# Inverse deviations by logarithm and exponential, a copy moved to ScalarE, and a sum put on a diagonal, in a two-layer attention and expert kernel

## The chip, the cores and the metric

The kernel runs on the 8 cores of one Trainium2 chip. Each core has a matrix engine (PE, with its weight loads shown as PEld), a vector engine (VectorE, DVE in the rows), a scalar engine (ScalarE, ACT), GpSimd (POOL) and a queue engine that starts transfers (SP). Each core computes one of 8 batch entries, with all weights, and the cores exchange nothing. The metric is the device time of the slowest core in microseconds (us). A profiled execution shows a span, from the first to the last instruction of a core, and the time of the whole execution beside it.

## The reference, cut to what matters

For each batch entry, `x` is 128 rows of 256 features, and `ctx` (called `mem` in the kernel) is 128x256 as well. Four residual steps follow one another:

```python
def _layernorm(x, axis=-1, eps=1e-05):
    m = jnp.mean(x, axis=axis, keepdims=True)
    v = jnp.var(x, axis=axis, keepdims=True)
    return (x - m) / jnp.sqrt(v + eps)

x = x + L0_xattn(_layernorm(x), ctx, ...)   # 16 heads over the features, projections, mask
x = x + L0_ffn(_layernorm(x), ...)          # 16 experts of 176 units, top 4, and a shared one of 704
x = x + L1_xattn(_layernorm(x), ctx, mask)  # softmax(h @ ctx.T / 16, masked) @ ctx
x = x + L1_ffn(_layernorm(x), ...)          # 32 experts of 96 units, top 8
return x
```

The second attention is the third step: 128x128 scores over 256 features, a softmax over the 128 rows of `ctx`, and a readout from `ctx`. Four layer norms need four inverse deviations, one per row.

## The kernel before, in words

Each engine runs its own list of instructions in the order in which it is written, and semaphores order the engines among each other. There is no planner; the order is written out by hand. The work has four stages.

The first attention (up to about 38 us) takes the scores of the 16 heads in units on the matrix engine. The first expert stage (7 groups of up to 512 units) and the second one (6 groups) run `experts(first, last, layer)` on the matrix engine: for each group the products with the gate and up weights (`front`, L929), the turning of the gated units (`turn_units`, L939), and the down product (`down`, L950). Weights are split in a high and a low part for these products, the high part on ScalarE (L403), the low part on VectorE and GpSimd (L313), in pieces that the engines' lists carry between their other steps. The rows of the norm go into the expert products without their deviation: the inverse deviation `rstd` is multiplied in by the SiLU (L487) and the router. The rows are held as `hT_hi` (ScalarE, L472) and `hT_lo` (VectorE, L637), both read from the turned sum in `ps_turn`.

Norm `i` (0 to 3) has its moments on VectorE (L536, L537), then `root(i)` on ScalarE (L408, a square root), then `by_deviation(i)` on VectorE (L542, a reciprocal). The square root, the exponential and the SiLU stand in different table sets of ScalarE, and the program loads a set by hand wherever it is needed: ten loads in all (L438, L454, L468, L508, L510, L514, L516, L522, L525, L527).

Between the two expert stages lies the second attention. VectorE adds the experts' result to `x` (L691). The matrix engine turns `x` (`turn(2, x)`, L896), VectorE takes the moments and copies the turned rows to `hT` (L707), and the matrix engine makes the scores (L993). Meanwhile the root, the reciprocal, two scales (L709, L710) and the rows less their mean, `h` (L546), are made. VectorE takes the maximum (L713), ScalarE the exponential with its sum (L518), the matrix engine turns the weights `att` (L997), ScalarE copies them (L521). The readout is not divided by the softmax's sum. Instead the rows `h` are multiplied by that sum (L718), and both are added up in `ps_turn`: `h` turned by a product with the identity (L1001), and the readout (L1005). A norm doesn't see the row's common factor once the root is corrected by it (L727). The sum is read as `hT_hi` by ScalarE, and the second expert stage starts. Fillers on zeros (`stay_warm`, L736) stand between the matrix engine's waits.

Of the kernel before, what the change touches and what calls it, by code (L numbers as in the profile page):

```python
# [13 lines left out]
ALU = mybir.AluOpType  # L14
ACT = mybir.ActivationFunctionType
# [7 lines left out]
P = 128  # L23
D = 256
KT = D // P
# [7 lines left out]
EPS = 1e-5  # L33
# [98 lines left out]
def program(nc, a, out):  # L132
    with ExitStack() as ctx:
        def sb(name, shape, dt=F32):
            return ctx.enter_context(nc.sbuf_tensor(name, shape, dt))

        def sem(name):
            return ctx.enter_context(nc.semaphore(name))
# [8 lines left out]
        mem_c = sb("mem_c", [P, D])  # L147
        memT = sb("memT", [P, KT, P])
        h = sb("h", [P, D])
# [30 lines left out]
        mv = sb("mv", [P, 2])  # L180
        mem_mv = sb("mem_mv", [P, 2])
        rstd = sb("rstd", [P, 4])
        hT = sb("hT", [P, KT, P])
        hT_hi = sb("hT_hi", [P, KT, P], F32R)
        hT_lo = sb("hT_lo", [P, KT, P], F32R)
        rout = sb("rout", [P, 6, E1 + 8])
        rcol = sb("rcol", [P, 8])
        weight = sb("weight", [P, 2])
        top8 = sb("top8", [P, 8])
        by_scale = sb("by_scale", [P, 2])  # L190
        att = sb("att", [P, P])
# [4 lines left out]
        ident = late[:, AT_IDENT:AT_IDENT + P]  # L196
# [12 lines left out]
        ps_turn, ps_logits = ps[2][:, 0:D], ps[2][:, D:D + E1]  # L209
# [9 lines left out]
            sem(n) for n in ("zeroed", "consts", "ident_ready", "mask_ready", "sel_ready", "routers_split"))  # L219
        names = ("proj", "high", "low", "filled", "stacked", "v_done", "v_ready", "cleared", "blocks_A", "blocks_V", "blocks_P", "s1", "max", "q2_built", "q2_ready", "s2", "exp", "pv", "half_copied", "centre", "deviation", "gathered", "read", "read_turned")  # L220
        A = {n: sem("a_" + n) for n in names}
        names = ("stat", "root", "normed", "turned")
        N = [{n: sem(f"n{i}_{n}") for n in names} for i in range(4)]
        names = ("hT_hi", "hT_lo", "logits", "shift", "sg_in", "expd", "comb", "x_added")
        R = [{n: sem(f"r{i}_{n}") for n in names} for i in range(2)]
        names = ("mem_c", "mem_turned", "memT", "x_added", "hT", "scores", "top", "exp", "pT", "pT_copied", "scaled", "read", "hT_built", "mask")
        B = {n: sem("b_" + n) for n in names}
        hi_done, lo_done = {w: sem("hi_" + w) for w in "AV"}, {w: sem("lo_" + w) for w in "VP"}
        names = ("g", "silu", "u", "gated", "turned", "copied", "down")
# [172 lines left out]
        def _(act):  # L402
            high = Splitter(act, "A", lambda o, i: act.activation(o, i, ACT.Copy))  # L403

            def root(i):
                act.wait_ge(N[i]["stat"], 1)
                times = float(D) ** 2 if i == 1 else 1.0
                act.activation(rstd[:, i:i + 1], mv[:, 1:2], ACT.Sqrt, bias=EPS * times, scale=times).then_inc(N[i]["root"], 1)  # L408

            def high_part(i, kind, bias):  # L410

# [3 lines left out]
            def stack(n):  # L415

                dst, const = slots_of(n)
                act.wait_ge(A["filled"], n + 1)
                act.activation(dst, ps_fill(n), ACT.Identity, bias=const).then_inc(A["stacked"], 1)
# [7 lines left out]
            def copy_half(half):  # L427
                act.wait_ge(A["pv"], 2 * (half + 1))
                act.activation(halves[:, half, :], ps_half[half], ACT.Copy).then_inc(A["half_copied"], 1)
# [5 lines left out]
                act.activation(prob[:, i % PROBS, :], ps_exp(i)[:, :], ACT.Exp, scale=float(HD) ** -0.5).then_inc(A["exp"], 1)  # L435

            act.dma_start(proj[:, :], a["proj"]).then_inc(LD["proj"], 16)
            act.preload_act_table(ACT.Sqrt)  # L438
            root(0)

            act.wait_ge(LD["proj"], 16)
# [4 lines left out]
            for c in range(DIRECT_BLOCKS):  # L446
                act.wait_ge(A["cleared"], c + 1)
                act.wait_ge(A["filled"], 2 * c + 1)
                for g in (0, 3):
                    dst, src, const = direct_block(c, g)  # L450
                    act.activation(dst, src, ACT.Identity, bias=const).then_inc(A["blocks_A"], 1)
                    if g == 0:
                        stack(2 * c + 1)
            act.preload_act_table(ACT.Exp)  # L454
            act.wait_ge(LD["late"], 16)
            act.activation(ident_r[:, :], ident, ACT.Copy).then_inc(ident_ready, 1)
            for i in range(HEADS + LAG):
# [7 lines left out]
                if i in EARLY_HIGH:  # L465
                    high.until(EARLY_HIGH[i])
            copy_half(1)
            act.preload_act_table(ACT.Sqrt)  # L468

            def features(turned, f):  # L470
                act.wait_ge(turned, 1)
# [2 lines left out]
            def router(layer, f):  # L474
                e = (E0, E1)[layer]
                act.wait_ge(f["shift"], 1)
                act.activation(rout[:, 1, 0:e], rout[:, 0, 0:e], ACT.Exp, accum_out=rcol[:, 1:2]).then_inc(f["expd"], 1)
                if layer == 0:
                    act.wait_ge(f["sg_in"], 1)
                    act.activation(rcol[:, 4:5], rcol[:, 3:4], ACT.Exp, scale=-1.0).then_inc(f["expd"], 1)  # L480
# [24 lines left out]

            features(N[1]["turned"], R[0])
            root(1)
            act.preload_act_table(ACT.Exp)  # L508
            router(0, R[0])
            act.preload_act_table(ACT.Silu)  # L510
            experts(0, G0 - 1)

            high.until(G0 + BETWEEN)
            act.preload_act_table(ACT.Sqrt)  # L514
            root(2)
            act.preload_act_table(ACT.Exp)  # L516
            act.wait_ge(B["top"], 1)
            act.activation(att[:, :], ps[4][:, 0:P], ACT.Exp, bias=rcol[:, 0:1], scale=by_scale[:, 0:1],  # L518
                           accum_out=rcol[:, 1:2]).then_inc(B["exp"], 1)
            act.wait_ge(B["pT"], 1)  # L520
            act.activation(attT[:, :], ps[5][:, 0:P], ACT.Copy, scale=valid[:, 0:1]).then_inc(B["pT_copied"], 1)  # L521
            act.preload_act_table(ACT.Sqrt)  # L522
            features(B["hT_built"], R[1])
            root(3)
            act.preload_act_table(ACT.Exp)  # L525
            router(1, R[1])
            act.preload_act_table(ACT.Silu)  # L527
            experts(G0, GROUPS - 1)
# [2 lines left out]
        def _(dve):  # L531
            link = Chain(dve, dve_chain)
# [6 lines left out]
            def by_deviation(i):  # L539

                dve.wait_ge(N[i]["root"], 1)
                link(dve.reciprocal(rstd[:, i:i + 1], rstd[:, i:i + 1]))  # L542

            def less_mean(i):
                dve.wait_ge(N[i]["stat"], 1)
                return dve.tensor_scalar(h[:, :], x[:, :], mv[:, 0:1], None, ALU.subtract)  # L546
# [156 lines left out]

            dve.wait_ge(B["x_added"], 1)
            moments(2, x)
            dve.wait_ge(N[2]["turned"], 1)
            dve.tensor_copy(hT[:, :, :], ps_turn.rearrange("p (k n) -> p k n", k=KT)).then_inc(B["hT"], 1)  # L707
            by_deviation(2)
            link.aside(dve.tensor_scalar(by_scale[:, 0:1], rstd[:, 2:3], float(D) ** -0.5, None, ALU.mult))  # L709
            link.aside(dve.tensor_scalar(by_scale[:, 1:2], rstd[:, 2:3], -float(D) ** -0.5, None, ALU.mult))  # L710
            link(less_mean(2))
            dve.wait_ge(B["scores"], 1)
            link(dve.tensor_reduce(rcol[:, 2:3], ps[4][:, 0:P], AX, ALU.max))  # L713

            dve.scalar_tensor_tensor(rcol[:, 0:1], rcol[:, 2:3], LEAST, by_scale[:, 1:2], ALU.max, ALU.mult).then_inc(B["top"], 1)
            dve.wait_ge(B["exp"], 1)
            link(dve.tensor_scalar(weight[:, 0:1], rcol[:, 1:2], LEAST_WEIGHT, None, ALU.max))
            dve.tensor_scalar(h[:, :], h[:, :], weight[:, 0:1], None, ALU.mult).then_inc(B["scaled"], 1)  # L718
            link(dve.reciprocal(weight[:, 1:2], weight[:, 0:1]))

            dve.wait_ge(B["hT_built"], 1)
# [10 lines left out]
        def _(pe):  # L732
            def stay_warm(n, bank=7):

                for _ in range(n):
                    pe.matmul(ps[bank][:, :], zeros[:, 0:P], zeros[:, :], start=True, stop=True)  # L736
# [235 lines left out]
            for k in range(KT):  # L972
                for s in range(KT):
                    m = pe.matmul(ps_turn[:, k * P:(k + 1) * P], centre[:, int(k != s), :], read_t[:, s, :], start=False,  # L974
                                  stop=(k == s == KT - 1), skip_group_check=True)
# [20 lines left out]
            pe.wait_ge(B["exp"], 1)  # L996
            pe.transpose(ps[5][:, 0:P], att[:, :], ident).then_inc(B["pT"], 1)  # L997
            stay_warm(WARM_COPY)
            pe.wait_ge(B["scaled"], 1)
            for k in range(KT):  # L1000
                pe.matmul(ps_turn[:, k * P:(k + 1) * P], h[:, k * P:(k + 1) * P], ident, start=(k == 0), stop=False,  # L1001
                          skip_group_check=True)
            pe.wait_ge(B["pT_copied"], 1)
            for k in range(KT):
# [98 lines left out]
```

## Time and profile before

| | |
|---|---|
| time, median of 3 runs | 116.05 us (116.01 to 116.07) |
| the profiled execution | 115.92 us |
| its span on the slowest core | 113.7 us (all cores: 113.1 to 113.7) |
| matrix engine busy | 105.9 us (93%) |
| VectorE busy | 76.3 us (67%) |
| ScalarE busy | 72.5 us (64%) |
| GpSimd busy | 41.1 us (36%) |
| chain that ended last, by engine | PE 84%, DMA 4%, ACT 4%, DVE 3% |

Busy shares are averages over the whole span. What an engine's time is worth in one place is read from the chain of work that ended last, and from what each instruction there waited for.

### The profile page before, as it was taken

To read this page: it belongs to the slowest core of one execution; us is meant where nothing else is said; L and a number is where in the kernel's file an instruction comes from. 1 tells how busy PE (TensorE), PEld (TensorE's weight loads), DVE (VectorE), ACT (ScalarE), POOL (GpSimd) and SP (SyncE) were. 2 spreads that over 40 slices of the span, in tenths; PEclk is the share of its full clock that TensorE was granted. 3 is DMA by queue.
4 is the path that set the end of the run, shared out by engine and by line. 5 is a ranking of instruction groups with operands and counts; after the bars stand their busy time and mean duration, and the time that the engine had idled before them with its cause. 6 is when DMAs were issued, how large, how long until landed. Compare 5 with 4: busy or idle time off the path is not lost.

```text
span 113.7 us, 1806 instructions; the slowest of 8 cores (113.1 to 113.7 us)
## 1 busy us (share of the span) xinstructions
PE 105.9 (93%) x570; PEld 78.3 (69%) x570; DVE 76.3 (67%) x197; ACT 72.5 (64%) x130; POOL 41.1 (36%) x55
## 2 busy tenths in 40 slices
PE   5889999999997899999999999997899999999990
PEld 2334486556653688888888898734687888888870
DVE  0666999465998458999948658673669998240401
ACT  4246947497876189899584954977499997222300
POOL 7981089994524000412422404130000899000000
PEclk9999999999999999999999999999999999999999
DMA  3899999999992027206999999999970000000001
GB/s 87 129 306 288 352 322 366 340 326 359 344 353 75 0 68 206 98 0 187 233 269 310 298 330 326 317 310 324 342 267 6 0 0 0 0 0 0 0 0 46
DMA packets 6784, 21.56 MB, mean 190 GB/s; under 512 B 884, under 2 KB 1784, under 8 KB 6776
## 3 DMA queue, kind: packets, MB, share of 16 engines
q1 hardware_dynamic: 6632, 21.32, 60.1%
q10 hardware_dynamic: 144, 0.13, 0.4%
q8 instruction: 4, 0.07, 0.2%
q14 instruction: 4, 0.03, 0.1%
HBM read 21.32 MB, written 0.13 MB: 189 GB/s over the span
## 4 chain that ended last, share of the span: by engine, by line
PE 84%; DMA 4%; ACT 4%; DVE 3%; issue 1%; SPq 1%; DVEq 0%
PE ps L929 32%; PE ps L950 20%; PE ps L736 5%; PE ps L939 5%; PE ps L787 4%; DMA sel_in<-in_sel 4%; PE ps L776 4%; PE ps L817 4%; PE ps L753 2%; PE ps L801 2%; ACT L522 1%; PE ps L827 1%; PE ps L974 1%; PE ps L798 1%; DVE x L691 1%
## 5 line engine op out<-in xcount | busy, mean ns | idle before, releaser
L313 POOL TENSOR_TENSOR w_lo<-raw,w_hi 128x512 fp32r<-128x512 f32 x19 | 29.1, 1543 | 48.9 <-ACT w_hi L403 46.5
L403 ACT ACTIVATE w_hi<-raw 128x512 fp32r<-128x512 f32 x48 | 27.4, 626 | 0.0
L313 DVE TENSOR_TENSOR w_lo<-raw,w_hi 128x512 fp32r<-128x512 f32 x33 | 26.3, 846 | 1.5 <-ACT w_hi L403 1.4
L950 PE MATMUL ps<-w_down,unitT 128*128 128x256 f32 (+1 forms) x104 | 24.5, 380 | 0.0
L678 DVE SCALAR_TENSOR_TENSOR arena<-arena,rout,ps 128x96 f32<-128x96 f32 (+12 forms) x59 | 15.2, 324 | 11.0 <-ACT arena L487 10.3
L950 PEld LDWEIGHTS ps<-w_down,unitT 128*128 128x128 f32 (+1 forms) x104 | 18.8, 190 | 2.4 <-issue 0.3
L929 PE MATMUL ps<-w_hi,hT_hi 128*128 128x512 f32 (+1 forms) x52 | 18.0, 427 | 0.6 <-ACT hT_hi L472 0.6
L929 PE MATMUL ps<-w_hi,hT_lo 128*128 128x512 f32 (+1 forms) x52 | 16.2, 393 | 0.0
L929 PE MATMUL ps<-w_lo,hT_hi 128*128 128x512 f32 (+1 forms) x52 | 16.2, 392 | 0.0
L736 PE MATMUL ps<-zeros 128*128 128x512 bf16 x42 | 13.7, 423 | 1.5 <-DVE zeros L580 1.2
L487 ACT ACTIVATE arena<-ps,rstd 128x512 f32<-128x512 f32 (+1 forms) x13 | 8.8, 685 | 9.7 <-PE ps L929 9.7
L565 DVE TENSOR_REDUCE neg_max<-ps 128x2 f32<-128x512 f32 x16 | 10.8, 690 | 4.8 <-PE ps L776 4.8
L493 ACT ACTIVATE unitT<-ps 128x512 f32<-128x512 f32 x13 | 7.8, 598 | 6.6 <-PE ps L939 6.2
L435 ACT ACTIVATE arena<-ps 128x512 f32<-128x512 f32 x16 | 9.2, 596 | 4.1 <-PE ps L787 3.9
L929 PEld LDWEIGHTS ps<-w_hi,hT_lo 128*128 128x128 f32 x52 | 9.8, 188 | 2.2
L929 PEld LDWEIGHTS ps<-w_lo,hT_hi 128*128 128x128 f32 x52 | 9.7, 187 | 2.2
L929 PEld LDWEIGHTS ps<-w_hi,hT_hi 128*128 128x128 f32 x52 | 9.3, 189 | 2.7 <-ACT hT_hi L472 1.2
L736 PEld LDWEIGHTS ps<-zeros 128*128 128x128 bf16 x42 | 3.6, 107 | 6.7 <-issue 4.6
L776 PE MATMUL ps<-k_bd,q_st 128*128 128x512 f32 x16 | 7.9, 492 | 0.2
L939 PE MATMUL ps<-late,arena 128*128 128x128 f32 (+1 forms) x52 | 7.8, 272 | 0.0
L939 PEld LDWEIGHTS ps<-late,arena 128*128 128x128 f32 (+1 forms) x52 | 6.4, 140 | 1.7
L787 PE MATMUL ps<-q_st,k_bd 128*128 128x256 f32 x32 | 7.1, 309 | 0.3 <-ACT q_st L425 0.2
(152 smaller groups left out, 113.6 us busy)
## 6 DMA issues: line engine op xcount, KB each, us to landing
raw<-in_weights SPq DMA_DIRECT2D x26, 512.0 KB, 9.1
w_down<-in_weights SPq DMA_DIRECT2D x13, 512.0 KB, 9.2
late<-in_late SPq DMA_DIRECT2D x1, 242.0 KB, 4.0
gather<-in_gather SPq DMA_DIRECT2D x1, 144.0 KB, 11.3
proj<-in_proj ACTq DMA_DIRECT2D x1, 131.0 KB, 3.0
x<-in_x SPq DMA_DIRECT2D x1, 128.0 KB, 2.8
mem<-in_mem SPq DMA_DIRECT2D x1, 128.0 KB, 2.7
out_x<-x SPq DMA_DIRECT2D x1, 128.0 KB, 1.9
```

The source lines that it names most:

```text
L313: eng.tensor_tensor(piece("lo", j, p), piece("raw", j, p), piece("hi", j, p).bitcast(F32), ALU.subtract).then_inc(lo_done[who], 1)
L403: high = Splitter(act, "A", lambda o, i: act.activation(o, i, ACT.Copy))
L435: act.activation(prob[:, i % PROBS, :], ps_exp(i)[:, :], ACT.Exp, scale=float(HD) ** -0.5).then_inc(A["exp"], 1)
L487: act.activation(gate[:, j % 2, 0:n], ps[j % 2][:, 0:n], ACT.Silu, scale=rstd[:, layer:layer + 1]).then_inc(F["silu"], 1)
L565: dve.tensor_reduce(neg_max[:, c % 2, t, :].rearrange("p (g n) -> p g n", g=PER)[:, pair * PAIR:(pair + 1) * PAIR, ROW_MAX], ps[4 + i % 2] ...
L678: ins = dve.scalar_tensor_tensor(unit[:, j % 2, at:end], gate[:, j % 2, at:end], comb[:, e:e + 1], ps[4 + j % 2][:, at:end], ALU.mult, ALU ...
L736: pe.matmul(ps[bank][:, :], zeros[:, 0:P], zeros[:, :], start=True, stop=True)
L776: pe.matmul(ps[4 + i % 2][:, :], q_st[:, c, t * P:(t + 1) * P], k_bd[:, c, pair * PAIR:(pair + 1) * PAIR, :], start=True, stop=True).then_ ...
L787: m = pe.matmul(ps_exp(i)[:, g * D:(g + 1) * D], k_bd[:, c, pair * PAIR + g, s * P:(s + 1) * P], q2_st[:, c % 2, :], start=True, stop=True)
L929: m = pe.matmul(o, rows_part[:, k, :], weights_part[:, slot, b, k * UNITS:k * UNITS + n], start=(i == 0), stop=(i == len(steps) - 1))
L939: m = pe.transpose(ps[6 + j % 2][0:n, c * P:(c + 1) * P], unit[:, j % 2, c * P:c * P + n], ident)
L950: m = pe.matmul(ps_acc, unitT[0:n, j % 2, u], w_down[0:n, j % DOWN_RING, w], start=(j == first and c == 0), stop=(j == last and c == chunk ...
```

## The change

The inverse deviation is made on ScalarE alone, as exp(-0.5 ln(v + eps)), with a wait between the two. Both functions and the copies stand in one table set, so six of the ten table loads are gone; those left are one ahead of everything, one ahead of the second attention, and one ahead of each expert stage's SiLU. VectorE's reciprocal is gone; for the second norm, whose rows are 256 times too large, a multiply by 1/256 takes its place. In the second attention the turned rows are copied by ScalarE, ahead of its root, and VectorE subtracts the mean in that time. The softmax's sum is multiplied onto the identity, `weigh`, a diagonal, and the matrix engine's product of `h` with this diagonal takes the place of the product of the scaled `h` with the identity. New semaphores are `log` for each norm and `centred`.

```diff
@@ root(i), ScalarE
                 act.wait_ge(N[i]["stat"], 1)
-                times = float(D) ** 2 if i == 1 else 1.0
-                act.activation(rstd[:, i:i + 1], mv[:, 1:2], ACT.Sqrt, bias=EPS * times, scale=times).then_inc(N[i]["root"], 1)
+                act.activation(log_var[:, i:i + 1], mv[:, 1:2], ACT.Ln, bias=EPS).then_inc(N[i]["log"], 1)
+                act.wait_ge(N[i]["log"], 1)
+                act.activation(rstd[:, i:i + 1], log_var[:, i:i + 1], ACT.Exp, scale=-0.5).then_inc(N[i]["root"], 1)
@@ ScalarE, start, first attention and its end
-            act.preload_act_table(ACT.Sqrt)
+            act.preload_act_table_set("natural_log_exp_and_others")
             root(0)
...
-            act.preload_act_table(ACT.Exp)
             act.wait_ge(LD["late"], 16)
...
             copy_half(1)
-            act.preload_act_table(ACT.Sqrt)
...
             root(1)
-            act.preload_act_table(ACT.Exp)
             router(0, R[0])
             act.preload_act_table(ACT.Silu)
@@ ScalarE, second attention
             high.until(G0 + BETWEEN)
-            act.preload_act_table(ACT.Sqrt)
+            act.preload_act_table_set("natural_log_exp_and_others")
+            act.wait_ge(N[2]["turned"], 1)
+            act.activation(hT[:, :, :], ps_turn.rearrange("p (k n) -> p k n", k=KT), ACT.Copy).then_inc(B["hT"], 1)
             root(2)
-            act.preload_act_table(ACT.Exp)
             act.wait_ge(B["top"], 1)
...
-            act.preload_act_table(ACT.Sqrt)
             features(B["hT_built"], R[1])
             root(3)
-            act.preload_act_table(ACT.Exp)
             router(1, R[1])
@@ by_deviation(i), VectorE
                 dve.wait_ge(N[i]["root"], 1)
-                link(dve.reciprocal(rstd[:, i:i + 1], rstd[:, i:i + 1]))
+                if i == 1:
+                    link(dve.tensor_scalar(rstd[:, 1:2], rstd[:, 1:2], 1.0 / D, None, ALU.mult))
@@ VectorE, second attention
             moments(2, x)
-            dve.wait_ge(N[2]["turned"], 1)
-            dve.tensor_copy(hT[:, :, :], ps_turn.rearrange("p (k n) -> p k n", k=KT)).then_inc(B["hT"], 1)
+            less_mean(2).then_inc(B["centred"], 1)
             by_deviation(2)
             link.aside(dve.tensor_scalar(by_scale[:, 0:1], rstd[:, 2:3], float(D) ** -0.5, None, ALU.mult))
-            link.aside(dve.tensor_scalar(by_scale[:, 1:2], rstd[:, 2:3], -float(D) ** -0.5, None, ALU.mult))
-            link(less_mean(2))
+            link(dve.tensor_scalar(by_scale[:, 1:2], rstd[:, 2:3], -float(D) ** -0.5, None, ALU.mult))
...
-            dve.tensor_scalar(h[:, :], h[:, :], weight[:, 0:1], None, ALU.mult).then_inc(B["scaled"], 1)
+            dve.tensor_scalar(weigh[:, :], ident, weight[:, 0:1], None, ALU.mult).then_inc(B["scaled"], 1)
@@ matrix engine, second attention
+            pe.wait_ge(B["centred"], 1)
             pe.wait_ge(B["scaled"], 1)
             for k in range(KT):
-                pe.matmul(ps_turn[:, k * P:(k + 1) * P], h[:, k * P:(k + 1) * P], ident, start=(k == 0), stop=False,
+                pe.matmul(ps_turn[:, k * P:(k + 1) * P], h[:, k * P:(k + 1) * P], weigh[:, :], start=(k == 0), stop=False,
                           skip_group_check=True)
```

## Rows read from the trace of the kernel before

**Rows 1.** The page's head: the span of the profiled execution.
```profile
span 113.7 us, 1806 instructions; the slowest of 8 cores (113.1 to 113.7 us)
```

**Rows 2.** Busy us (instructions) of each engine by stretch, clock, DMA.
```profile
80.20:111.00 30.80, 30.68 (x150) 25.56 (x150) 17.93 (x64) 16.73 (x29) 8.42 (x3) 1.00 0.14 51
```

**Rows 3.** The chain that ended last, 74 to 81 us: start us, us, what.
```profile
74.34 0.43 DVE x L691
...
75.44 0.32 DVE hT L707
...
75.81 0.73 PE ps L993 x4
...
76.63 0.30 DVE rcol L713
...
78.51 1.28 ACT L522
...
79.81 0.40 ACT hT_hi L472
...
80.24 0.96 PE ps L929 x3
```

**Rows 4.** The timeline, 73 to 80 us: start us, us, engine line op.
```profile
73.38 1.28 ACT L514 ACT_TABLE_LOAD   x1
...
74.82 0.44 PE L896 MATMUL ps<-late,x 128*128 128x128 f32 x2
...
75.48 0.20 ACT L408 ACTIVATE rstd<-mv 128x1 f32<-128x1 f32 x1 [0.81 <-DVE mv L537]
...
77.92 0.38 PE L736 MATMUL ps<-zeros 128*128 128x512 bf16 x1
77.92 0.35 DVE L718 TENSOR_SCALAR h<-h,weight 128x256 f32<-128x256 f32 x1
...
78.33 0.71 PE L1001 MATMUL ps<-late,h 128*128 128x128 f32 x4
...
78.88 0.61 PE L1005 MATMUL ps<-attT,mem_c 128*128 128x128 f32 x4
```

**Rows 5.** Groups of instructions on ScalarE: busy us, mean ns, idle before.
```profile
L522 ACT ACT_TABLE_LOAD x1 | 1.3, 1283 | 0.0
...
L472 ACT ACTIVATE hT_hi<-ps 128x256 fp32r<-128x256 f32 x2 | 0.8, 386 | 1.8 <-PE ps L974 1.7
```

**Rows 6.** Groups of instructions on VectorE, shapes kept apart.
```profile
L655 DVE TENSOR_SCALAR rout<-rout,rcol 128x32 f32<-128x32 f32 x1 | 0.2, 241 | 0.0
...
L709 DVE TENSOR_SCALAR by_scale<-rstd 128x1 f32<-128x1 f32 x1 | 0.2, 153 | 0.0
```

**Rows 7.** The timeline at the start, 6 to 9 us.
```profile
6.33 0.43 DVE L587 CAST sel<-sel_in 128x512 fp32r<-128x512 uint8 x1 [0.52 <-DMA sel_in<-in_sel]
...
6.67 0.92 DVE L551 SCALAR_TENSOR_TENSOR split_qk<-ps,proj,split_qk 128x256 fp32r<-128x256 f32 x2
...
8.19 0.50 PE L753 MATMUL ps<-split_qk,sel 32*128 32x256 f32 x2
```

**Rows 8.** The timeline of the first attention and the first router.
```profile
15.41 0.38 ACT L425 ACTIVATE q_st<-ps 128x256 fp32r<-128x256 f32 x1 [0.55 <-PE ps L801]
...
38.40 0.39 ACT L472 ACTIVATE hT_hi<-ps 128x256 fp32r<-128x256 f32 x1 [1.74 <-PE ps L974]
...
41.11 0.17 DVE L649 TENSOR_REDUCE rcol<-ps 128x1 f32<-128x16 f32 x1 [0.50 <-PE ps L912]
```

**Rows 9.** The timeline of the second router, 83 to 88 us.
```profile
83.37 0.23 ACT L477 ACTIVATE rout<-rout 128x32 f32<-128x32 f32 x1
...
85.78 2.65 DVE L678 SCALAR_TENSOR_TENSOR arena<-arena,rout,ps 128x96 f32<-128x96 f32 x12
...
88.00 0.60 PE L939 MATMUL ps<-late,arena 128*128 128x128 f32 x4
```

More of the change, by code:

```diff
@@ L182, in program @@
         rstd = sb("rstd", [P, 4])
+        log_var = sb("log_var", [P, 4])
         hT = sb("hT", [P, KT, P])
@@ L188, in program @@
         weight = sb("weight", [P, 2])
+        weigh = sb("weigh", [P, P])
         top8 = sb("top8", [P, 8])
@@ L221, in program @@
         A = {n: sem("a_" + n) for n in names}
-        names = ("stat", "root", "normed", "turned")
+        names = ("stat", "log", "root", "normed", "turned")
         N = [{n: sem(f"n{i}_{n}") for n in names} for i in range(4)]
@@ L225, in program @@
         R = [{n: sem(f"r{i}_{n}") for n in names} for i in range(2)]
-        names = ("mem_c", "mem_turned", "memT", "x_added", "hT", "scores", "top", "exp", "pT", "pT_copied", "scaled", "read", "hT_built", "mask")
+        names = ("mem_c", "mem_turned", "memT", "x_added", "hT", "centred", "scores", "top", "exp", "pT", "pT_copied", "scaled", "read", "hT_built", "mask")
         B = {n: sem("b_" + n) for n in names}
```

## The prediction

> **What bounds the kernel now.** I read the page's head first, then the busy time by stretch, then the chain of work that ended last, and last the timeline and the groups of instructions around each edited line. The profiled execution took 115.92 us, with a span of 113.7 us on the slowest core [rows 1]. The times by stretch are for one question: where can an edit on ScalarE or VectorE reach the end at all? From 80.2 us to 111.0 us the matrix engine is busy for 30.68 of 30.80 us at a granted clock of 1.00, its full level of 2.4 GHz [rows 2]. That is the second expert stage. Whatever the other engines gain there buys nothing, but the whole stage starts when its first matmul gets its rows, and a shift of that start is a shift of the end. The same holds for the first expert stage, which starts at 38.8 us.
>
> So the place to look is the second attention, 74.3 to 80.2 us, where the chain changes engine at almost every step [rows 3]. The reader should see there that VectorE's copy of the turned rows (L707) ends at 75.76 and releases the score matmuls at 75.81, and that the longest single piece is a table load of 1.28 us (L522), which ends at 79.79 us; only then does ScalarE read the new rows (L472, 79.81 us), and the expert stage starts at 80.24 us. The timeline adds what was ready beside the chain: the turning matmuls end at 74.82 + 0.44 = 75.26 us, and the sum of rows and readout (L1005) at 78.88 + 0.61 = 79.49 us [rows 4].
>
> **Part 1: the copy of the turned rows goes to ScalarE.** It was queued behind VectorE's moments and ran until 75.76 us [rows 3]. ScalarE is free at 73.38 + 1.28 = 74.66 us, when its table load ends [rows 4], so it waits for the turning only. It starts an engine's handover after 75.26, about 0.04 us (an estimate from the 0.03 to 0.05 between L472's end at 80.21 and L929, and between L707's at 75.76 and L993 [rows 3]), so at 75.30 us. The nearest row for its length is ScalarE's other read of the same 128x256 from PSUM, 386 ns [rows 5]; VectorE's took 0.39 us. So it ends at 75.69 and the scores start at 75.73 instead of 75.81: 0.08 us gained. Bounds: 0.15 us if the turning is done 0.07 us before its modelled end, and 0 if ScalarE's handover is as long as the 0.09 us with which VectorE follows the score matmuls (76.54 to 76.63).
>
> VectorE now subtracts the mean in the place of the copy. That work was behind the two scales before; it has 0.5 us to spare, since nobody asks for the rows before the matmuls at 78.33 us [rows 4].
>
> **Part 2: logarithm, then exponential.** Each root was one ScalarE instruction of 0.20 us [rows 4] and a reciprocal on VectorE; now it is two of ScalarE with a wait between, and no reciprocal (for the second norm a multiply of about 0.15 us stands in its place [rows 6]). No row shows ScalarE waiting for itself; I take 0.04 us for it, with 0 below and 0.1 above (about half an instruction). So a root costs 0.24 us more on ScalarE and about 0.2 less on VectorE: at most 0.1 us net, and what covers it differs by place.
> At the first norm VectorE's rows would come up to 0.1 us later. VectorE next waits 0.52 us for a transfer anyway, and the low part of the queries ends at 6.67 + 0.92 = 7.59 us, 0.60 before the matmuls that need it at 8.19 us [rows 7]. Cost nothing; without that cover, 0.1 us.
> At the second norm VectorE next waits 0.50 us for the router's logits [rows 8]: nothing.
> At the third the root is behind the copy: logarithm 75.71 to 75.91, exponential to 76.15, the two scales (0.15 us, the second started 0.07 us after the first) to about 76.40, and the maximum can go at 76.44. The scores release it 0.08 us before its old start of 76.63, at 76.55 [rows 3]. The margin is only 0.11 us; cost taken as nothing, up to 0.1.
> At the fourth the exponential of the router follows with no load between; it stood at 83.37 us behind one, and can come some 0.2 us earlier against the matmuls. But the turning that needs the gated units begins at 88.00 us, and the gating started at 85.78 us for 12 segments in 2.65 us, the first six of which are enough [rows 9]. So it gains nothing.
>
> **Part 3: ten table loads become four.** All ten before took 1283 ns each, whatever the set; one of them stands in [rows 5]. Most are covered already: the load in the first attention lies ahead of an idle wait of 0.55 us and of splits that simply move forward 1.28 us; the one before the first expert stage lies ahead of an idle wait of 1.74 us [rows 8]; the one at 75.7 us runs beside the scores; the one behind the last root was just shown to be off the matmuls' path, and the one behind the second root stands in the same order of work. The uncovered one is L522. Without it ScalarE reads the sum when L1005 ends, 79.49 + 0.04 = 79.53 instead of 79.81: 0.28 us gained. The gain is not 1.28, because most of that load lay beside matmuls which were still running. Bounds 0.24 to 0.30, from the hundredths of these rows.
>
> **Part 4: the sum on a diagonal.** The rows are no longer scaled by the sum (128x256, 0.35 us, L718); a 128x128 identity is. The matmuls L1001 began at 78.33, 0.06 after the scaled rows at 78.27 [rows 4]. The nearest row with a scalar read from memory is 128x32 at 241 ns [rows 6]; between 241 at 32 columns and 352 at 256, 128 columns come to 241 + 111 x 96/224 = 289 ns, 0.06 us less. Bounds: 0 and 0.11 (as short as 241). The matmuls are the same number, with the same shapes; the filler ahead of them ends at 77.92 + 0.38 = 78.30, moves forward by part 1's 0.08 too, and need not be over when they start (L1005 starts at 78.88 while L1001 runs until 79.04 [rows 4]), so it does not hold them back; if it did, 0.03 of the 0.06 would be left. The operand L1005 waits for, ScalarE's copy, ends just ahead of the load's start at 78.51 [rows 3], and moves forward by part 1's 0.08; L1005 would start at 78.74, later than that. So the 0.06 passes on in full, and both gains add to part 3's, because with L522 gone this chain sets when L472 starts.
>
> **Sum.** 0.08 + 0.28 + 0.06 = 0.42 us. The first matmul of the second expert stage comes at 79.82 instead of 80.24, and everything behind it 0.42 earlier: 115.92 - 0.42 = 115.50 for the profiled execution, a span of 113.3. That execution lies 0.13 under the median, so on the median 116.05 - 0.42 = 115.63 us. The bounds add to gains between 0.24 (0 + 0.24 + 0) and 0.56 (0.15 + 0.30 + 0.11), less 0.1 where part 2 costs.
>
> **A rule that speaks against it.** Every load in the trace is 1.283 us, and L472 starts 0.02 us after L522 ends [rows 3, 5]. The Trainium skill, "ScalarE: Activation LUTs", section "What ACT_TABLE_LOAD costs", puts a switch of set at 1283 ns plus a drain of about 1380 ns, 2.66 us in all. The trace agrees with the first figure and shows no drain behind L522. By the rule the gain of part 3 would be no larger, and the load at 73.38 would end at 76.04; the rival below prices that.
>
> **Rivals.**
> *The scales come last.* ScalarE's queue now holds copy, logarithm, exponential, all ahead of the scales that the maximum's consumer needs. If each of the three takes 0.08 us more than assumed, the margin of 0.11 is overdrawn by 0.13, and as much of the gain is lost at 77.15. For it: a wait of ScalarE for itself is in no row. Against: the handovers worked out above from the chain are 0.03 to 0.09 us [rows 3]. Gain about 0.25, 115.80 us. Chance 0.12.
> *The change doesn't take the load away, or something else was last.* A load put back ahead of L472 by the set's lacking a function, or the sum of L1005 being later than its modelled end by 0.28: then only part 1 and part 4 remain, 0.14 or less, and with a load still there nothing at all: 115.91 to 116.05 us. Against: the loads in the trace are those that the program writes, and L1005's end agrees with the spacing of its kind. Chance 0.07.
> *Slower: the load at 73.38 is longer.* The first thing that ScalarE does behind it is now on the chain: the copy at 75.30, where before it was the root at 75.48 [rows 4]. A load of over 1.92 us delays it, and from 2.34 us on it takes more than the whole gain. At twice the length in the rows, 2.57 us, the copy would start at 75.97, 0.67 late: 0.67 - 0.42 = 0.25 slower, 116.30 us. Against it stands every load in the trace. Chance 0.05. By the 2.66 us of the Trainium skill's page above it would be 0.32 slower, 116.37 us.
>
> **How the numbers follow.** Forecast 0.76, the rivals 0.12, 0.07 and 0.05. About 0.2%, 0.23 us, is what a measurement of this kernel can tell from no change. The forecast's own bounds, 0.24 to 0.56, give 115.49 to 115.81 us, all faster; half of the first rival falls in it too, the rest of it and the second are no change, and a little of the second rival's place goes to slower for costs at the start that I have set at nothing. Faster 0.81, same 0.13, slower 0.06. The range takes in the first rival and a few hundredths for differences between runs: 115.42 to 115.88.
>
> **What would show it.** Right: four loads; the copy on ScalarE at about 75.3 us, ending at 75.7; the maximum still released by the scores; L472's successor waiting for the matmuls of L1005 and not for a load; the expert stage 0.4 us earlier relative to the addition that ends the first (74.34 to 80.24 before, 5.90 us, to 5.48), and 30.7 us long as before. Wrong: the maximum or the exponential waiting for the scales; a load ahead of the copy; a matmul idle inside the second expert stage; anything before 74.3 us moved by over 0.1 us.

## The result and the profile after

The changed kernel takes 115.02 us (median of 6 runs) against 116.06 for the kernel before in the same rounds: a ratio of 0.9913 (0.9899 to 0.9927), 1.01 us faster (0.85 to 1.17). A repetition gave 0.9927 (0.9914 to 0.9940), 0.85 us. The forecast was 0.42 us, and the time lies 0.40 below the lower end of its range. So the question is not whether the forecast gain came, but where the other half came from.

The page's head says it for the span, which answers to [rows 1]:

```profile
span 112.9 us, 1802 instructions; the slowest of 8 cores (112.7 to 113.0 us)
```

To find the place, I cut both traces at the same instructions: *first expert stage* from its first product (L929 before, L927 after) to the addition that ends it (L691); *second attention* from there to the first product of the second expert stage, with the time until the sum-weighted rows (L1001, after L1000) in brackets; *second expert stage* from there to the last addition. The table has the medians of the eight cores, which agree on each stage within 0.05 us; stages below are given to about 0.01 us.

```
us            first expert   second attention   second expert
before           35.50         5.89 (3.99)          30.72
after            35.28         5.54 (3.94)          30.48
difference       -0.22        -0.35                -0.24
```

The second attention gave 0.35 of the 0.42 forecast. The two expert stages, in which the change has no edit that could reach the end, gave 0.46 together. The sum is 0.81. It is close to the 0.85 of the repetition; the first comparison is 0.20 larger, which lies just beyond its interval, and I assign that to nothing.

The chain of the changed kernel through the second attention (start us, us, engine and line), to be laid beside [rows 3]:

```profile
75.18 0.39 ACT hT L516
75.61 0.73 PE ps L991 x4
76.44 0.30 DVE rcol L711
...
76.96 0.56 ACT att L519 x2
...
77.89 0.21 PE ps L734
78.10 0.06 issue
78.16 0.68 PE ps L1000 x4
78.84 0.45 PE ps L1004 x4
...
79.76 1.65 PE ps L927 x6
...
110.24 0.42 DVE x L691
```

The load that stood ahead of the reading of the rows is gone; the sum's products (L1004) now release it. The timeline of the same stretch (the bracket is the idle time before and what ended it), beside [rows 4]:

```profile
73.26 1.28 ACT L514 ACT_TABLE_LOAD   x1
...
74.22 0.42 DVE L691 TENSOR_TENSOR x<-x,ps 128x256 f32<-128x256 f32 x1 [0.54 <-PE ps L948]
74.70 0.44 PE L894 MATMUL ps<-late,x 128*128 128x128 f32 x2
...
75.18 0.38 ACT L516 ACTIVATE hT<-ps 128x256 f32<-128x256 f32 x1 [0.63 <-PE ps L894]
...
75.36 0.35 DVE L546 TENSOR_SCALAR h<-x,mv 128x256 f32<-128x256 f32 x1
75.46 0.19 ACT L409 ACTIVATE log_var<-mv 128x1 f32<-128x1 f32 x1
...
75.68 0.20 ACT L411 ACTIVATE rstd<-log_var 128x1 f32<-128x1 f32 x1
75.92 0.15 DVE L708 TENSOR_SCALAR by_scale<-rstd 128x1 f32<-128x1 f32 x1 [0.20 <-ACT rstd L411]
75.99 0.14 DVE L709 TENSOR_SCALAR by_scale<-rstd 128x1 f32<-128x1 f32 x1
...
76.44 0.29 DVE L711 TENSOR_REDUCE rcol<-ps 128x1 f32<-128x128 f32 x1 [0.31 <-PE ps L991]
...
77.73 0.29 DVE L716 TENSOR_SCALAR weigh<-late,weight 128x128 f32<-128x128 f32 x1
...
78.13 0.52 PEld L1000 LDWEIGHTS ps<-weigh,h 128*128 128x128 f32 x4 [0.42 <-issue]
78.16 0.68 PE L1000 MATMUL ps<-weigh,h 128*128 128x128 f32 x4
78.68 0.61 PE L1004 MATMUL ps<-attT,mem_c 128*128 128x128 f32 x4
...
79.33 0.38 ACT L473 ACTIVATE hT_hi<-ps 128x256 fp32r<-128x256 f32 x1 [1.04 <-PE ps L1004]
```

One thing here does not fit the forecast: the diagonal `weigh` is done at 78.02, but the products that read it start at 78.16, and the note on their weight load is "issue" (a wait for nothing that the profile shows), not VectorE.

The busy time in the second expert stage (as [rows 2]: length, then PE, PEld, DVE, ACT, POOL, granted clock, DMA):

```profile
79.70:110.30 30.60, 30.47 (x151) 25.57 (x150) 17.72 (x63) 15.64 (x30) 8.42 (x3) 1.00 0.17 58
```

The matrix engine is as full as before, at the same granted clock of 1.00, so the stage did not lose a wait. Its work itself became shorter. The split products (the weights and the rows are each held as a high and a low part, and three pairs of parts are multiplied), by operand pair with minimum/median/maximum ns on core 7, show which. First the kernel before:

```profile
L929 PE MATMUL ps<-w_lo,hT_hi x52: 362/394/397, 39.1 to 103.7; 128*128 128x512 f32 x48, 128*128 128x448 f32 x4
...
L929 PE MATMUL ps<-w_hi,hT_lo x52: 362/394/402, 39.6 to 104.1; 128*128 128x512 f32 x48, 128*128 128x448 f32 x4
```

Then the kernel after, where the same instructions have the same shapes and number:

```profile
L927 PE MATMUL ps<-w_lo,hT_hi x52: 362/389/398, 39.5 to 103.3; 128*128 128x512 f32 x48, 128*128 128x448 f32 x4
...
L927 PE MATMUL ps<-w_hi,hT_lo x52: 365/389/403, 40.0 to 103.8; 128*128 128x512 f32 x48, 128*128 128x448 f32 x4
```

On this core 394 ns became 389; on three of the eight cores the first of these pairs has a median of 393 after the change. The recorded duration of a product overlaps the next one, so the mean time from one start to the next says more: over all cores it fell from 233.1 to 230.1 ns for the first pair and from 232.8 to 229.0 for the second (128x512 alone). There are three operand pairs of 52, so 156 products; 0.46 us over them is 2.9 ns each on the mean. Nothing in the diff names these products. But it allocates two new arrays, and one of them, `log_var` (16 bytes of a partition, 32 with rounding), stands ahead of `hT`, `hT_hi` and `hT_lo`. By the program's memory map `hT_hi` went from byte 215648 of each partition to 215680. That gave two theories beside that of the waits:

- **Theory P (place; Theory L in the expectations):** the 0.46 us come from the 32 bytes by which the rows' two parts moved, not from anything the change computes.
- **Theory S (schedule; Theory R in the expectations), its rival:** they come from the changed order of ScalarE's and VectorE's work.

And for the 0.06 us that the second attention lacks:

- **Theory W:** the second wait (`centred`) ahead of the products costs it.
- **Theory F, its rival:** the filler ahead of them (L734) holds them.

### The profile page after: what moved, and what is told of

The parts are those of the page before. It is cut to its first block, busy times and chain, and to the rows that moved or that the text cites. A ratio compares the mean times of both kernels' runs of the same rounds, so it can differ in the third digit from the quotient of the medians.

```text
span 112.9 us, 1802 instructions; the slowest of 8 cores (112.7 to 113.0 us)
## 1 busy us (share of the span) xinstructions
PE 106.1 (94%) x570; PEld 78.6 (70%) x570; DVE 75.5 (67%) x193; ACT 65.6 (58%) x129; POOL 42.3 (37%) x55
## 4 chain that ended last, share of the span: by engine, by line
PE 91%; ACT 3%; DVE 2%; issue 1%; DVEq 0%; ACTq 0%
PE ps L927 32%; PE ps L948 20%; PE ps L734 9%; PE ps L937 5%; PE ps L785 4%; PE ps L774 4%; PE ps L815 4%; PE ps L751 2%; PE ps L799 2%; PE ps L825 1%; PE ps L972 1%; PE ps L796 1%; PE ps L749 1%; PE ps L833 1%; PE ps L991 1%
## 5 line engine op out<-in xcount | busy, mean ns | idle before, releaser
L315 POOL TENSOR_TENSOR w_lo<-raw,w_hi 128x512 fp32r<-128x512 f32 x19 | 30.3, 1603 | 46.9 <-ACT w_hi L405 44.6
L927 PE MATMUL ps<-w_hi,hT_hi 128*128 128x512 f32 (+1 forms) x52 | 17.9, 425 | 0.3 <-ACT hT_hi L473 0.3
L927 PE MATMUL ps<-w_lo,hT_hi 128*128 128x512 f32 (+1 forms) x52 | 16.1, 390 | 0.0
L927 PE MATMUL ps<-w_hi,hT_lo 128*128 128x512 f32 (+1 forms) x52 | 16.0, 389 | 0.0
L734 PE MATMUL ps<-zeros 128*128 128x512 bf16 x42 | 14.2, 436 | 1.6 <-DVE zeros L580 1.2
L927 PEld LDWEIGHTS ps<-w_hi,hT_lo 128*128 128x128 f32 x52 | 9.8, 188 | 2.1
L927 PEld LDWEIGHTS ps<-w_lo,hT_hi 128*128 128x128 f32 x52 | 9.8, 188 | 2.0
L927 PEld LDWEIGHTS ps<-w_hi,hT_hi 128*128 128x128 f32 x52 | 9.3, 189 | 2.3 <-ACT hT_hi L473 0.9
L734 PEld LDWEIGHTS ps<-zeros 128*128 128x128 bf16 x42 | 3.7, 108 | 6.8 <-issue 4.6
```

What stands on the lines that cost most here:

```text
L315: eng.tensor_tensor(piece("lo", j, p), piece("raw", j, p), piece("hi", j, p).bitcast(F32), ALU.subtract).then_inc(lo_done[who], 1)
L927: m = pe.matmul(o, rows_part[:, k, :], weights_part[:, slot, b, k * UNITS:k * UNITS + n], start=(i == 0), stop=(i == len(steps) - 1))
```

## The experiments

Times against the kernel before are from the same rounds. Stages are given as first expert / second attention / second expert.

**1. The kernel before, with 32 unused bytes.** Only the place of the rows moves.

```
         rstd = sb("rstd", [P, 4])
+        pad = sb("pad", [P, 4])
```

> The kernel before with one unused array of 32 bytes per partition put where the change puts its logarithms, so that the turned rows' parts hT_hi and hT_lo, and all that follows them, lie 32 bytes further on; nothing else. Theory L (the shift in memory makes the expert products faster): first expert stage 35.50 to about 35.27 us, second 30.72 to about 30.48, second attention unchanged at 5.90; time 0.45 us less, about 115.6. Theory R (the expert stages are faster because ScalarE loads fewer tables or because of another of the written edits): 35.50, 5.90 and 30.72 us as before, time unchanged within 0.1 us.

Measured: 115.60 against 116.01 us, ratio 0.9966 (0.9952 to 0.9980), 0.39 us faster. Stages 35.28 / 5.89 / 30.50. The products:

```profile
L930 PE MATMUL ps<-w_lo,hT_hi x52: 362/389/398, 39.0 to 103.1; 128*128 128x512 f32 x48, 128*128 128x448 f32 x4
```

An array that nobody reads takes both expert stages to their length after the change and leaves the attention alone. Theory P holds, S is not needed.

**2. The kernel after, with the rows in their old place.** The two new arrays are allocated behind all others.

```
-        log_var = sb("log_var", [P, 4])
...
-        weigh = sb("weigh", [P, P])
...
         unitT = sb("unitT", [P, 2, UNITS])
+        log_var = sb("log_var", [P, 4])
+        weigh = sb("weigh", [P, P])
```

> The changed kernel with its two new arrays put behind all others, so that hT_hi and hT_lo lie where they lay before the change. Theory L: the expert stages go back to 35.50 and 30.72 us while the second attention stays at 5.54; the time lies 0.3 to 0.6 us below the kernel before instead of 1.04. Theory R: the expert stages stay at 35.27 and 30.48, the time stays 1.04 us below.

Measured: 115.57 against 116.01 us, 0.9954 (0.9940 to 0.9969), 0.53 us faster (0.36 to 0.70). Stages 35.50 / 5.54 / 30.72. The products are back:

```profile
L927 PE MATMUL ps<-w_lo,hT_hi x52: 362/394/397, 39.4 to 103.7; 128*128 128x512 f32 x48, 128*128 128x448 f32 x4
```

This is what the change computes, without what it displaces. The forecast 0.42 lies in this interval, and 0.53 + 0.39 = 0.92 makes up the whole of the measured 0.85 to 1.01.

**3. Part 3 alone.** In the kernel before, the load L522 is moved behind ScalarE's reading of the new rows.

```
-            act.preload_act_table(ACT.Sqrt)
             features(B["hT_built"], R[1])
+            act.preload_act_table(ACT.Sqrt)
```

> The kernel before with one line moved: the table load of the square root goes behind the reading of the new rows (hT_hi) instead of ahead of it. It tests the term of 0.28 us by itself. If the load alone is what was last there: second attention 5.90 to 5.62 us, expert stages unchanged, time 0.28 us less. If something else was last: less than 0.1 us.

Measured: 115.74 us, 0.9970 (0.9958 to 0.9983), 0.35 us faster. Stages 35.50 / 5.62 / 30.73: the attention is shorter by 0.27. Its timeline:

```profile
78.62 0.61 PE L1005 MATMUL ps<-attT,mem_c 128*128 128x128 f32 x4
...
79.27 0.38 ACT L472 ACTIVATE hT_hi<-ps 128x256 fp32r<-128x256 f32 x1 [1.04 <-PE ps L1005]
79.67 1.28 ACT L523 ACT_TABLE_LOAD   x1
79.70 0.73 PE L929 MATMUL ps<-w_hi,hT_hi 128*128 128x512 f32 x2
```

The reading follows the sum by 0.04 us, and the load lies beside the stage's products. The price of part 3 is confirmed within a hundredth.

**4. No filler ahead of the weighted rows.**

```
-            stay_warm(WARM_COPY)
             pe.wait_ge(B["centred"], 1)
             pe.wait_ge(B["scaled"], 1)
```

> The changed kernel without the one filler that stands ahead of the product of the rows with the diagonal. Theory F (the filler, and not VectorE's diagonal, is what that product waits for, in the changed kernel and already in the one before): the product starts about 0.05 us behind the diagonal, at 3.85 us after the addition instead of 3.94, and the second attention goes from 5.54 to about 5.45 us; time 0.1 us less than the changed kernel's. Rival (the product's start is bound by VectorE or by handing over): unchanged at 5.54 us.

Measured: 115.61 against 116.01 us, 0.9961 (0.9947 to 0.9976). Stages 35.28 / 5.54 (3.94) / 30.49, the same as after in every one. Theory F falls: without the filler the products start no earlier.

```profile
77.50 0.29 DVE L716 TENSOR_SCALAR weigh<-late,weight 128x128 f32<-128x128 f32 x1
...
77.91 0.52 PEld L999 LDWEIGHTS ps<-weigh,h 128*128 128x128 f32 x4 [0.44 <-issue]
77.94 0.68 PE L999 MATMUL ps<-weigh,h 128*128 128x128 f32 x4 [0.28 <-DVE weigh L716]
```

The engine is idle for 0.28 us and still starts 0.15 after `weigh`. The kernel's time is nevertheless 0.5 us worse than after's, on another chip, with equal spans: the time around the span has a median of 2.56 us (2.36 to 2.81), where the kernel before beside it has 2.14 (1.83 to 2.39). Why is open; it was not repeated.

**5. One wait in place of two.** The subtraction of the mean goes into VectorE's ordinary sequence, so that the wait for `scaled` covers it.

```
-            less_mean(2).then_inc(B["centred"], 1)
+            link(less_mean(2))
...
-            pe.wait_ge(B["centred"], 1)
             pe.wait_ge(B["scaled"], 1)
```

> The changed kernel, with the semaphore of the rows less their mean taken off the matrix engine's list: VectorE waits for them itself, before the scales, so that the product with the diagonal has one wait ahead of it instead of two. Theory W (the second wait is what keeps the product 0.11 us behind the diagonal, where the product of the scaled rows came 0.06 us behind them): the product starts at 3.86 to 3.89 us after the addition instead of 3.94, the second attention takes 5.47 to 5.50 us instead of 5.54; time 0.05 us less than the changed kernel's. Rival H (with the diagonal as the moving operand the product starts that late behind it whatever waits): 3.94 and 5.54 us, unchanged.

Measured: 114.89 against 115.95 us, 0.9906 (0.9892 to 0.9921), 1.09 us faster; the kernel after, repeated in the same rounds:

> The changed kernel once more, on the chip of the next three. Expected by both theories of the place in memory: about 1.0 us under the kernel before, with 35.27, 5.54 and 30.48 us in the three last stages.

gave 115.08, 0.85 faster, with stages 35.27 / 5.54 (3.93) / 30.48. With one wait they are 35.28 / 5.475 (3.845) / 30.48.

```profile
77.68 0.28 DVE L716 TENSOR_SCALAR weigh<-late,weight 128x128 f32<-128x128 f32 x1
...
78.02 0.52 PEld L999 LDWEIGHTS ps<-weigh,h 128*128 128x128 f32 x4 [0.35 <-DVE weigh L716]
78.02 0.71 PE L999 MATMUL ps<-weigh,h 128*128 128x128 f32 x4
```

The products now follow `weigh` (77.96) by 0.06, as forecast, and the note names VectorE. Theory W holds: the second wait cost 0.09 us at the products' start and 0.065 at the stage's, though it was fulfilled over two microseconds earlier (the rows less their mean are ready at 75.71). The trace of the kernel after shows what stands there, an instruction of the matrix engine's queue at the line of the wait for `scaled`:

```profile
L998 PEldq EVENT_SEMAPHORE  x1: 51/51/51, 78.1 to 78.1; - x1
```

It is this instruction, and not the weight load, that waits for `scaled`: on each core it starts 0.04 us after the end of `weigh`, takes 0.05, and the weight load (which has the wait for `centred`) starts 0.12 and the first product 0.15 after that end. With one wait there is no such instruction, and the load starts 0.05 and the product 0.06 after `weigh`. So the late semaphore had to pass through an instruction of its own. Whether the two waits written the other way round would cost nothing, no run shows.

By its time this version is 0.19 us under after's repetition, of which the stages show 0.065; the rest is in the time around the span, which scatters by more than that.

**6. Part 4 undone on top of that.** The rows are scaled again.

```
-            dve.tensor_scalar(weigh[:, :], ident, weight[:, 0:1], None, ALU.mult).then_inc(B["scaled"], 1)
+            dve.tensor_scalar(h[:, :], h[:, :], weight[:, 0:1], None, ALU.mult).then_inc(B["scaled"], 1)
```

(and `ident` in place of `weigh` in the products)

> The changed kernel with its fourth part undone: the rows are multiplied by the softmax's sum again and go through the product with the identity, with one wait ahead of it. If the diagonal saves the 0.06 us that the prediction gave it: product at 4.00 us after the addition, second attention 5.60 us. If theory W or H holds, the diagonal gained nothing as it was written: product at 3.92, second attention 5.50 to 5.54 us.

Measured: 114.95 us, 0.9918 (0.9905 to 0.9930). Stages 35.28 / 5.545 (3.91) / 30.49. So by the stages the diagonal is worth 0.065 to 0.07 us, the forecast's 0.06, where its second wait does not eat it; the times, 114.89 and 114.95 us, are too close to tell the two apart.

**7. Which place?** Experiment 1 with other sizes of `pad`, and one with the unused array behind `hT_lo`. Each stands on one profiled execution; in every kernel above, the eight cores of one execution agree on a stage within 0.05 us.

> The kernel before with 96 unused bytes ahead of hT, hT_hi and hT_lo, so that hT_hi starts at byte 215744, a multiple of 64 but not of 128; before it starts at 215648, a multiple of 32 but not of 64, and with the change at 215680, a multiple of 128. If what counts is a multiple of 64: expert stages 35.27 and 30.48 us. If it takes a multiple of 128: 35.50 and 30.72 us.

> The kernel before with 64 unused bytes ahead of hT, hT_hi and hT_lo: hT_hi starts 32 bytes past a multiple of 128. If only a multiple of 128 is fast: 35.5 and 30.7 us, as before.

> The kernel before with 32 unused bytes behind hT_lo instead of ahead of hT: only the arrays behind them move (the router's, the softmax's weights, unitT from 32 to 64 past a multiple of 128). If the place of hT_hi and hT_lo is what counts: 35.50 and 30.72 us as before. If that of unitT or of the router's arrays does: 35.27 and 30.48.

> The kernel before with 160 unused bytes ahead of hT, hT_hi and hT_lo: hT_hi starts at byte 215808, the next multiple of 128 behind the changed kernel's 215680 (and a multiple of 256). If a multiple of 128 is what counts: 35.27 and 30.48 us as in the changed kernel. If a multiple of 256 gains more: below that. If the one place 215680 was special: 35.50 and 30.72 or above.

> The kernel before with 288 unused bytes ahead of hT: hT_hi and hT_lo start 128 bytes past a multiple of 256, as in the changed kernel, but 256 bytes further on (384 past a multiple of 512, where the changed kernel's are at 128). If the place within 256 bytes is what counts: expert stages 35.27 and 30.48 us. If it is the place within 512 or a larger stretch: 35.50 and 30.72 us or above.

> The kernel before with 544 unused bytes ahead of hT: hT_hi and hT_lo lie 512 bytes further on than in the changed kernel, at 128 past a multiple of 512. If the place within 256 or within 512 bytes counts: 35.27 and 30.48 us. If it takes the place within 1024 or the one address: 35.50 and 30.72 us or above.

The weights' parts start 128 bytes past a multiple of 256 in all of these. `hT_hi` past a multiple of 256, and the stages:

```
pad in bytes     hT_hi past 256     first / second expert
none (before)         96               35.50 / 30.72
32 (experiment 1)    128               35.28 / 30.50
64                   160               35.58 / 30.77
96                   192               35.54 / 30.78
160                    0               35.53 / 30.72
288                  128               35.28 / 30.49
544                  128               35.27 / 30.50
32 behind hT_lo       96               35.51 / 30.73
```

Only one place of the five is short, and it comes back every 256 bytes. What lies behind the rows does not matter. Two guesses remained: that 128 past a multiple of 256 is good in itself, or that the rows' place must equal the weights' place.

**8. Every matmul operand at a multiple of 128.** Experiment 5 with five unused arrays; the weights' parts stay 128 past a multiple of 256, `hT_hi` comes to a multiple of 256.

```
         proj = sb("proj", [P, N_PROJ])
+        pad0 = sb("pad0", [P, 24])
...
         log_var = sb("log_var", [P, 4])
+        pad3 = sb("pad3", [P, 24])
```

> The kernel of e5_one_wait with five unused arrays of 64 or 96 bytes, so that all operands of the matrix engine start at a multiple of 128 bytes, those of the first attention, the softmax's weights and the turned units (unitT, before at 32 and with the change at 64 past a multiple of 128) too. If every product gains some 3 ns by it: the down products (104 of them) 0.3 us over the two expert stages, 35.27 to about 35.1 and 30.48 to about 30.35, the first attention 0.1 to 0.3 us, time 0.3 to 0.6 us under e5_one_wait. If only the expert products with hT_hi and hT_lo gain: 35.27, 5.48 and 30.48 us, time as e5_one_wait, 114.9 us.

Measured: 115.43 against 116.02 us, 0.9953 (0.9935 to 0.9971). Stages 35.545 / 5.48 / 30.73: rounder addresses, and what the place had given is lost again, 0.51 us of both stages.

**9. The weights moved as well.** Both the weights' parts (by 128 bytes ahead of them) and the rows' parts now start at multiples of 256.

```
+        front = sb("front", [P, 32])
         raw = sb("raw", [P, RING, SPLIT_BLOCKS, BLOCK])
...
+        pad = sb("pad", [P, 8])
         hT = sb("hT", [P, KT, P])
```

> The kernel before with 128 unused bytes ahead of everything and 32 ahead of hT: the weights' parts w_hi and w_lo start at a multiple of 256 (before and with the change at 128 past one), and hT_hi and hT_lo at a multiple of 256 too. If what counts is that the rows' parts and the weights' parts stand at the same place within 256 bytes: 35.27 and 30.48 us. If it is the place of the rows' parts alone (128 past a multiple of 256): 35.50 and 30.72 us or above, as with 160 bytes ahead of hT.

Measured, one execution of each: 115.25 against 115.70 us, stages 35.28 / 5.89 / 30.49, the short ones.

```profile
L931 PE MATMUL ps<-w_lo,hT_hi x52: 362/390/398, 39.5 to 103.7; 128*128 128x512 f32 x48, 128*128 128x448 f32 x4
```

The same place of the rows (0 past 256) was long with the weights at 128 (pad of 160, experiment 8) and is short with the weights at 0. So it is not the rows' place by itself, but their place relative to something ahead of them, modulo 256 bytes. The 128 bytes moved every array ahead of the rows, not the weights' parts alone; that these are the partner is an inference, from their being the only other operand in memory that these products read.

**10. The low part alone.** The unused array lies between `hT_hi` and `hT_lo`.

> The kernel before with 32 unused bytes between hT_hi and hT_lo: hT_lo lies where it lies in the changed kernel, hT_hi where it lay before. If each product gains by the place of its own stationary operand: a third of the gain, 35.42 and 30.64 us. If hT_lo's place alone makes all of it: 35.27 and 30.48; if hT_hi's alone: 35.50 and 30.72.

Measured, one execution of each: 115.50 against 115.70 us, stages 35.40 / 5.89 / 30.615, a little under half of the gain, where the products' own operand would have given a third.

```profile
L930 PE MATMUL ps<-w_hi,hT_hi x52: 361/397/585, 38.3 to 102.9; 128*128 128x512 f32 x48, 128*128 128x448 f32 x4
...
L930 PE MATMUL ps<-w_lo,hT_hi x52: 362/393/398, 38.9 to 103.3; 128*128 128x512 f32 x48, 128*128 128x448 f32 x4
...
L930 PE MATMUL ps<-w_hi,hT_lo x52: 362/389/403, 39.4 to 103.8; 128*128 128x512 f32 x48, 128*128 128x448 f32 x4
```

The products that read the moved part are at 389 (394 before), but those of the unmoved part do not behave alike. From start to start, over all cores, the three pairs in the order of the lines changed by +0.7, -2.3 and -2.9 ns against the kernel before, where experiment 1 gave -3.1, -2.6 and -3.7. So `w_lo` with `hT_hi` gained most of its time although neither of the two had moved. A product's own stationary operand (the part of the rows, which is loaded as its weights) is not all that counts, and no run here says what else does.

## Why the prediction was wrong

**The step that failed** is the term for the two expert stages: the prediction let them keep their length ("everything behind it 0.42 earlier", the second one "30.7 us long as before") and so counted nothing for them. It counted what each edit does and took everything else for unmoved. The diff also allocates, and the 32 bytes of `log_var` moved the operand of 156 products on the path (experiments 1 and 2). The stages came to 35.28 and 30.48 us, 0.46 us together less than before. One sign that it gave for being wrong appeared: the part before the attention moved, 35.50 to 35.28 from its first product. The prediction had asked for idle time or a late engine, not for a product that takes about 3 ns less.

**Part 1 was right.** The copy starts 0.04 after the turning (75.14 to 75.18) and takes 0.38 us; the scores start 1.39 us after the addition where they started 1.47 after it [rows 3]: 0.08.

**Part 2 was right, with more room than granted.** The exponential starts 0.03 after the logarithm's end (75.65 to 75.68); 0.04 was taken. The scales end at 76.13 and the maximum is released by the scores at 76.44, 0.31 us later; with the handover of 0.04 that the forecast allowed, a margin of 0.27 instead of 0.11. Most of that comes from the logarithm, which starts at 75.46, before the copy's recorded end at 75.56, and so 0.13 earlier after the addition than forecast. The rival "the scales come last" is refuted. (Its gain by its own terms was 0.42 - 0.13 = 0.29 and not about 0.25; nothing rests on it.)

**Part 3 was right**: 0.28 forecast and 0.27 in experiment 3. Four loads remain, and L473 waits for L1004. The rival that the load stays is refuted.

**Part 4 was mis-sized.** The multiply on the diagonal took 286 ns (forecast 289), so it did save its 0.06. But the forecast had the products 0.06 behind it as before and they came 0.14 after (78.02 to 78.16), because they now wait for two semaphores (experiment 5). The change has the `centred` wait in plain sight; the forecast counted who waits for it and that it is long fulfilled, and put nothing for the wait itself. Against the scaled rows behind one wait (experiment 6) the net is -0.025 at the products' start and nothing at the stage's end (5.545 and 5.54), in place of +0.06. That is why the attention gave 0.35 and not 0.42.

**The slower rival is refuted.** The load that starts at 73.26 ends at 74.54, and the copy starts with the turning at 75.18. The Trainium skill, "ScalarE: Activation LUTs", section "What ACT_TABLE_LOAD costs", adds a drain of about 1380 ns to a load; by that, as an estimate, the copy would have been held until 75.92. The trace agrees with the load's 1283 ns and shows no such drain behind it.

## What to carry to other kernels

When a diff adds, removes or resizes an on-chip array, list which matmul operands behind it move, and compare the stages that the edit does not touch before crediting the edit; one unused array in the old kernel (experiment 1) separates the two. Where a matmul-bound stage streams the same two operands hundreds of times, try shifting one of them within 256 bytes: some 3 ns a product were nearly half of this change. It is a thing to try and not a rule, as the down products in experiment 8 gained nothing. Price a second wait ahead of a matrix product on the chain at some hundredths even if it is long fulfilled, and fold it into a wait that is there anyway.

## What the runs showed that was not expected

- A 128x512 product of split parts takes about 3 ns more or less (medians on core 7: 394 and 389 ns) by where the rows' part lies modulo 256 bytes relative to the arrays ahead of it, most likely to the weights' part. The Trainium skill, "SBUF — State Buffer", section "SBUF: two separate sides", says that the matrix engine's port never waits on anyone. That need not be contradicted, since the engine's own two reads may meet each other (a guess), but whoever reads from it that place is free is corrected by 0.46 us here. Which part of memory or engine does it stays open. Nor does it hold for every product: in experiment 8, by the sizes of the arrays, `unitT` and `w_down` come to the same place modulo 256 (32 bytes apart before), and the down products keep their 380 ns.
- A second wait that was fulfilled long before delayed a product by about 0.09 us: the trace has an instruction of 0.05 us in the matrix engine's queue that waits for the late semaphore, and it is gone where there is one wait.
- With one filler less the time around the span was about 0.4 us longer (experiment 4, one chip). I have no cause for it.
